# A nine-stage encoder on one core: gates of the three-layer experts by DMA, earlier gates and other bank shares in the two-layer experts, last scan step in halves

### What is the reference?

```python
def _L0_ffn_ref(...):             # stage f0, "switch": 8 experts, hidden 256, one expert a token
    probs = softmax(x @ gate_w + gate_b); idx = argmax(probs)
    kept = (position of the token among those of its expert) < C      # a running count
    y_tok = (relu(x @ w1[idx] + b1[idx]) @ w2[idx] + b2[idx]) * (prb * kept)
def _L1_ffn_ref(...):             # stage f1, "mask": 8 experts, hidden 128, best two, weight 1
    out = sum over e of mask[t, e] * (gelu(x @ W1[e] + b1[e]) @ W2[e] + b2[e])
def _L2_ffn_ref(...):             # stage f2, "probs": 6 experts of three layers of 64, best two
    h1 = relu(einsum('bsd,edh->bseh', x, w1) + b1)
    h2 = relu(einsum('bseh,ehf->bsef', h1, w2) + b2)
    expert_out = einsum('bsef,efo->bseo', h2, w3) + b3
    combined = sum(take_along_axis(expert_out, top_i) * routing_weights)
def _L3_ffn_ref(...):             # stage f3, "logits": 8 experts, hidden 128, best two by softmax
    out = einsum('ted,te->td', relu(x @ W1 + b1) @ W2 + b2, combine)
# the attention before f3: h = dA_t * h + dBx_t ; y = einsum('bds,bs->bd', h, c_t), over 16 states
```

### What does the change do?

- f2: the gates are no longer split in three and spread by matmuls. They are transposed after the fifth unit (`ROWS_AT`), stored to DRAM, and loaded back by 12 broadcasting DMAs into `gs`, from which VectorE multiplies. Third layers start one unit before the last middle layer. The first layers share one pair of banks instead of two.
- f0, f1, f3: fewer units go ahead (`EARLY` 22, 14, 16 become 16, 10, 12); in f0 and f3 the routing activation and the transposes come after fewer units. f1 and f3 have four output banks instead of two. In f0 the kept gates are stored without a copy, the probability constants come after the early units, and the bias constants in the loop's fourth turn.
- scan: of the last product GpSimd does 512 columns and VectorE the other 512; TensorE sums and VectorE multiplies by `z` in halves.

```diff
-EARLY = {"switch": 22, "mask": 14, "logits": 16}
-GATES_AFTER = {"switch": 8, "mask": 6, "logits": 10}
-ROUTED_AFTER = {"switch": 4, "mask": 8, "logits": 6}
-FIRST_COUNTED = 12
+EARLY = {"switch": 16, "mask": 10, "logits": 12}
+GATES_AFTER = {"switch": 5, "mask": 6, "logits": 8}
+ROUTED_AFTER = {"switch": 2, "mask": 8, "logits": 5}
+FIRST_COUNTED, BIAS_AT = 12, 6
...
-    if kind == "logits":
-        nc.vector.tensor_tensor(tg[:, :, 0:e2], by_tile(o1), by_tile(o2), ALU.add).then_inc(s["gates"], 1)
-        return 1
-    steps.settle(v, nc.vector.tensor_tensor(o1[:, :, :], o1[:, :, :], o2[:, :, :], ALU.add))
-
-    for part in range(3):
-        at = tg[:, :, part * e2:part * e2 + e2]
-        steps.settle(v, nc.vector.tensor_copy(r["low"][:, :, :], by_tile(o1)))
-        copied = nc.vector.tensor_copy(at, r["low"][:, :, :])
-        if part == 2:
-            copied.then_inc(s["gates"], 1)
-        else:
-            steps.settle(v, copied)
-            steps.settle(v, nc.vector.tensor_tensor(by_tile(o1), by_tile(o1), at, ALU.subtract))
+    nc.vector.tensor_tensor(tg[:, :, 0:e2], by_tile(o1), by_tile(o2), ALU.add).then_inc(s["gates"], 1)
...
-        const_bank = [chip.psum[:, n] for n in (0, 1, 2, 0, 1, 2)]
+        out_bank = [chip.psum[:, n] for n in ((0, 1) if switch else (0, 1, 2, 7))]
+        n_out = len(out_bank)
+        const_bank = [chip.psum[:, n] for n in (2, 7, 2, 7, 2, 7)]
...
-            kept = chip.gate_rows[name]
+            kept, gates = chip.gate_rows[name], cnt if switch else r["rows"]
             for c in range(NCH):
                 sp.wait_ge(s["rows_sb"], 1 if switch else c + 1)
-                sp.dma_start(kept[:, c * CH:(c + 1) * CH], r["rows"][0:e2, c * CH:(c + 1) * CH]).then_inc(s_kept[c], 16)
+                sp.dma_start(kept[:, c * CH:(c + 1) * CH], gates[0:e2, c * CH:(c + 1) * CH]).then_inc(s_kept[c], 16)
...
-                if h == 0 and q >= 2:
-                    pe.wait_ge(s["scaled"], q - 1)
+                if h == 0 and q >= n_out:
+                    pe.wait_ge(s["scaled"], q - n_out + 1)
                 pe.wait_ge(s["act"], n + 1)
                 for b in range(NB):
-                    last = nc.tensor.matmul(pa[64 * b:64 * b + 64, q % 2, 0:CH], second_w(e, h),
+                    last = nc.tensor.matmul(out_bank[q % n_out][64 * b:64 * b + 64, 0:CH], second_w(e, h),
...
-                for n in range(NCH):
-                    constant(n)
                 pe.wait_ge(s["total"], 1)
                 nc.tensor.matmul(pc[0:e2, 1, 0:1], chip.w("shift", rows=e2), cnt[:, NTOK - 1:NTOK],
                                  start=True, stop=True).then_inc(s["total"], 1)
                 for n in range(FIRST_COUNTED, early):
                     first(n)
-                pe.wait_ge(s["rows_sb"], 1)
-                for n in range(NCH, 2 * NCH):
+                pe.wait_ge(s["thr"], 1)
+                for n in range(NCH):
                     constant(n)
-                pe.wait_ge(s["const_sb"], 2 * NCH)
...
+                if switch and n == BIAS_AT:
+                    pe.wait_ge(s["rows_sb"], 1)
+                    for m in range(NCH, 2 * NCH):
+                        constant(m)
...
-                steps.settle(v, nc.vector.tensor_scalar(thr[:, :], pc[0:e2, 1, 0:1], -1.0, float(CAPACITY), ALU.mult, ALU.add))
-                steps.settle(v, nc.vector.scalar_tensor_tensor(cnt[:, :], cnt[:, :], thr[:, :], r["rows"][0:e2, :],
-                                                               ALU.is_le, ALU.mult))
-                nc.vector.tensor_copy(r["rows"][0:e2, :], cnt[:, :]).then_inc(s["rows_sb"], 1)
+                nc.vector.tensor_scalar(thr[:, :], pc[0:e2, 1, 0:1], -1.0, float(CAPACITY), ALU.mult, ALU.add).then_inc(s["thr"], 1)
+                v.wait_ge(s["thr"], 1)
+                nc.vector.scalar_tensor_tensor(cnt[:, :], cnt[:, :], thr[:, :], r["rows"][0:e2, :],
+                                               ALU.is_le, ALU.mult).then_inc(s["rows_sb"], 1)
...
+ROWS_AT = 4
...
+        gs = sb("f2gs", [128, NCH, NB, n_p, CH])
+        r = route_tiles(chip, sb, name, n_e, e2)
...
-        first_bank = [chip.psum[:, 4:6], chip.psum[:, 2:4]]
-        mid_bank = [chip.psum[:, 6:8], chip.psum[:, 0:2]]
-        gate_bank = [chip.psum[:, 2:4], chip.psum[:, 6:8]]
-        out_bank = [chip.psum[:, n] for n in (0, 1, 5)]
-        centred_in, variance_in = (2, 3, 4), (6, 7, 0)
+        router_bank = (0, 1, 5)
+        first_bank = chip.psum[:, 2:4]
+        mid_bank = [chip.psum[:, 4:6], chip.psum[:, 6:8]]
+        out_bank = [chip.psum[:, n] for n in (0, 1, 0)]
+        row_bank = [chip.psum[:, n] for n in (0, 1, 0)]
+
+        @block.sync
+        def _(sp):
+            kept = chip.gate_rows["f2"]
+            for c in range(NCH):
+                sp.wait_ge(s["rows_sb"], c + 1)
+                sp.dma_start(kept[0:e2, c * CH:(c + 1) * CH], chunk(r["rows"][0:e2], c)).then_inc(s_kept[c], 16)
+            rows = kept[0:e2, :].rearrange("(b p k) n -> k b p n", b=NB, k=2)
+            for c in range(NCH):
+                sp.wait_ge(s_kept[c], 16)
+                for k in range(2):
+                    for b in range(NB):
+                        sp.dma_start(gs[64 * k:64 * k + 64, c, b], rows[k, b, :, c * CH:(c + 1) * CH].unsqueeze(0)
+                                     .to_broadcast([64, n_p, CH])).then_inc(s_gate[c], 16)
+
+        centred_in, variance_in = (2, 3, 4), (6, 7, 5)
...
-                if u >= 2:
-                    pe.wait_ge(s["first_act"], u - 1)
+                if u:
+                    pe.wait_ge(s["first_act"], u)
                 for b in range(NB):
                     half = slice(64 * b, 64 * b + 64)
-                    nc.tensor.matmul(first_bank[u % 2][:, b, 0:CH], deep.w1[half, p].rearrange("p k n -> p (k n)"),
+                    nc.tensor.matmul(first_bank[:, b, 0:CH], deep.w1[half, p].rearrange("p k n -> p (k n)"),
...
-            def spread(u):
-
-                c, p = divmod(u, n_p)
-                if u >= 2:
-                    pe.wait_ge(s["gated"], u - 1)
-                if p == 0:
-                    pe.wait_ge(s["rows16_sb"], c + 1)
-                if u == 0:
-                    pe.wait_ge(s["rows_sb"], 1)
-                if u == 1:
-                    pe.wait_ge(s["mid_act"], n_units)
-                for b in range(NB):
-                    last = nc.tensor.matmul(gate_bank[u % 2][:, b, 0:CH], deep.sel[:, p, b].rearrange("p k n -> p (k n)"),
-                                            chunk(r["rows16"][0:k_rows], c), start=True, stop=True)
-                last.then_inc(s["spread"], 1)
...
+            def gate_rows(c):
+
+                if c == 0:
+                    pe.wait_ge(s["gates"], 1)
+                if c == 2:
+                    pe.wait_ge(s["rows_sb"], 1)
+                for j in range(3 * c, 3 * c + 3):
+                    last = nc.tensor.transpose(row_bank[c][0:e2, TT * (j % 3):TT * (j % 3) + TT], r["tg"][:, j, :],
+                                               chip.w("ident", rows=TT, cols=TT))
+                last.then_inc(s["rows"], 1)
+
             first(1)
-            for u in range(n_units - 1):
+            for u in range(n_units):
                 mid(u)
                 if u + 2 < n_units:
                     first(u + 2)
-            pe.wait_ge(s["gates"], 1)
-            pe.wait_ge(s["first_act"], n_units)
-            for j in range(NT):
-                last = nc.tensor.transpose(pb[0:k_rows, j // 3, TT * (j % 3):TT * (j % 3) + TT], r["tg"][:, j, :],
-                                           chip.w("ident", rows=TT, cols=TT))
-                if j % 3 == 2:
-                    last.then_inc(s["rows"], 1)
-            mid(n_units - 1)
-            pe.wait_ge(s["sel"], NB)
-            spread(0)
-            pe.wait_ge(s["mid_act"], n_units - 1)
-            third_bias(0)
-            spread(1)
-            pe.wait_ge(s["w3"], 2)
-            for u in range(n_units):
+                if u == ROWS_AT:
+                    gate_rows(0)
+                    gate_rows(1)
+                if u == ROWS_AT + 1:
+                    gate_rows(2)
+                if u == ROWS_AT + 2:
+                    pe.wait_ge(s["rows_sb"], NCH)
+                    third_bias(0)
+                    third_bias(1)
+                    pe.wait_ge(s["w3"], 2)
+                if u == n_units - 2:
+                    third(0)
+            for u in range(1, n_units):
+                if u == 2 * n_p:
+                    third_bias(2)
                 third(u)
...
             def gate(u):
-                v.wait_ge(s["spread"], u + 1)
+                c, p = divmod(u, n_p)
+                if p == 0:
+                    v.wait_ge(s_gate[c], 64)
                 v.wait_ge(s["mid_act"], u + 1)
                 if u >= 2:
                     v.wait_ge(s["third"], u - 1)
-                nc.vector.tensor_tensor(hg[:, u % 2], h2[:, u], gate_bank[u % 2][:, :, 0:CH], ALU.mult).then_inc(s["gated"], 1)
```

(118 more changed lines are left out.)

11 lines of the change are left out of this document (removed).

### Where does the old version spend its time?

How to read it: one execution, slowest core, us unless ns; L and a number is a source line. 1 busy time by engine, 2 the same in 40 slices (tenths; PEclk the granted TensorE clock), 3 DMA queues, 4 the chain that set the end, 5 groups by cost and what they waited for, 6 DMA issues and landing times. The chain is left out here.

```text
span 566.9 us, 6249 instructions
## 1 busy us (share of the span) xinstructions
PE 472.1 (83%) x2008; PEld 222.9 (39%) x2008; DVE 316.3 (56%) x446; ACT 277.4 (49%) x393; POOL 131.0 (23%) x100
## 2 busy tenths in 40 slices
PE   3989999998899898787999976577776877798895
PEld 2355544443464442334543533122222332354331
DVE  0052440245535435573337579899996999646254
ACT  1074577550362761613570695465552655175830
POOL 0000100000000048100200002566662666300077
PEclk9999889998999999995999999699997999998999
DMA  8920009300000192200000200000000000000391
GB/s 285 420 89 1 1 9 215 80 1 0 2 0 1 42 212 50 99 0 0 1 1 0 76 0 0 0 1 0 0 0 1 0 0 0 0 1 1 88 217 35
DMA packets 13153, 27.33 MB, mean 48 GB/s; under 512 B 1392, under 2 KB 11392, under 8 KB 12232
## 3 DMA queue, kind: packets, MB, share of 16 engines
q1 hardware_dynamic: 12732, 26.94, 16.7%
q10 hardware_dynamic: 396, 0.07, 0.1%
HBM read 26.28 MB, written 0.72 MB: 48 GB/s over the span
## 5 line engine op out<-in xcount | busy, mean ns | idle before, releaser
L1727 POOL TENSOR_TENSOR a3pr<-a3hst,a3cs 128x1024 f32<-128x1024 f32 x32 | 75.3, 2354 | 51.7 <-DVE a3hst L1805 36.4
L1556 PE MATMUL psum<-a3pr,small 128*128 128x512 f32 x128 | 63.3, 617 | 24.0 <-POOL a3pr L1727 24.0
L1805 DVE TENSOR_TENSOR_SCAN a3hst<-a3da,a3h,psum 128x1024 f32<-128x1024 f32 x32 | 75.1, 2347 | 4.2 <-DVE psum L1801 0.2
L1679 ACT ACTIVATE a3cs<-psum 128x1024 f32<-128x1024 f32 x32 | 32.7, 1023 | 46.2 <-POOL a3pr L1727 34.0
L860 POOL TENSOR_TENSOR h<-h,f1ge 128x342 f32<-128x342 f32 x24 | 20.4, 850 | 140.7 <-DVE f1ge L903 138.0
L215 ACT ACTIVATE sq<-psum 128x342 f32<-128x342 f32 x30 | 13.6, 455 | 74.2 <-PE psum L164 72.7
L820 ACT ACTIVATE f0hs<-psum,f0slab 128x684 f32<-128x684 f32 x48 | 37.8, 828 | 21.7 <-PE psum L737 21.6
L199 PE MATMUL psum<-small 128*128 128x342 f32 x134 | 43.2, 462 | 1.4 <-PEq L665 1.4
L1556 PEld LDWEIGHTS psum<-a3pr,small 128*128 128x128 f32 x128 | 21.9, 189 | 55.3 <-POOL a3pr L1727 39.6
L1801 DVE TENSOR_TENSOR psum<-a3u,psum 128x1024 f32<-128x1024 f32 x32 | 38.7, 1209 | 5.1 <-PE psum L1540 4.7
L737 PE MATMUL psum<-xl,f0slab 64*128 64x342 f32 x192 | 38.2, 517 | 2.5 <-ACT f0hs L820 1.2
(11 more groups left out here) (337 smaller groups left out, 772.9 us busy)
## 6 DMA issues: line engine op xcount, KB each, us to landing
f0gs<-f_gate_rows SPq DMA_DIRECT2D x10, 342.0 KB, 9.2
f1gs<-f_gate_rows SPq DMA_DIRECT2D x10, 342.0 KB, 9.7
f3gs<-f_gate_rows SPq DMA_DIRECT2D x10, 342.0 KB, 9.3
xt<-x_dram SPq DMA_DIRECT2D x2, 1152.0 KB, 8.3
f0slab<-f_slab_dram SPq DMA_DIRECT2D x1, 1804.0 KB, 18.8
xt<-x_dram SPq DMA_DIRECT2D x2, 896.0 KB, 12.4
f2slab<-f_slab_dram SPq DMA_DIRECT2D x1, 1350.0 KB, 5.6
f1slab<-f_slab_dram SPq DMA_DIRECT2D x1, 1032.0 KB, 24.1
```

Source lines behind the costliest of these rows:

```text
L1556: last = nc.tensor.matmul(y_bank[:, half], chip.w("ident"), pr[:, k, 512 * half:512 * half + 512], start=False, stop=False, skip_group_che ...
L1679: nc.scalar.activation(cs[:, k], c_at, ACT.Copy).then_inc(s["c_sb"], 1)
L1727: nc.gpsimd.tensor_tensor(pr[:, k], hst[:, k], cs[:, k], ALU.mult).then_inc(s["prod"], 1)
L1805: nc.vector.tensor_tensor_scan(hst[:, k], da[:, k], b_at[k], h0[:, b, bass.ds(2 * i + k, 1)], ALU.mult, ALU.add).then_inc(s["scan"], 1)
```

### What were the times without the change?

| what | value |
|---|---|
| time, median of 3 (lowest to highest) | 570.93 us (570.61 to 571.52) |
| time of the profiled execution, and its span | 568.65 us, 566.9 us |
| busy: PE, DVE, ACT, POOL | 472.1 (83%), 316.3 (56%), 277.4 (49%), 131.0 us (23%) |
| mean granted TensorE clock, share of full | 0.956 |
| DMA over the whole span | 27.33 MB, mean 48 GB/s |
| first layers of f0, f1 and f3: one eviction by ACT (L820) | 828 ns |
| gates of f0, f1, f3: loads of 342 KB, issue to landing | 9.2, 9.7, 9.3 us (medians) |
| stage f2: first router matmul, last residual add of VectorE (L1438) | begins 274.36, begins 312.09 us |
| end of scan: output projection on PE (L1589) | begins 489.67 us |

### What did the forecast say?

Stages run in series, so savings were summed per stage, with f0 bound by TensorE: 2.2 + 2.2 + 0.8 + 1.1 - 3.4 = 2.9 us saved, 568.0 us, range 563.5 to 571.5.

### Faster or slower?

New time over old: 0.9942, so faster.

| | before | after |
|---|---|---|
| median of 9 runs (lowest to highest) | 570.61 us (568.61 to 571.52) | 567.27 us (564.67 to 569.93) |
| ratio, 95% interval | | 0.9942, 0.9918 to 0.9967 |
| profiled execution: time, span, mean granted clock | 568.65, 566.9 us, 0.956 | 569.93, 567.9 us, 0.939 |

The account below looks back on a forecast made before the run.

Parts of the forecast that it names:

- the 6.3 us summed: Forecast gains outside f2: 2.2 us in f3, 2.2 in f1, 0.8 in f0, 1.1 at the scan's end.
- the 3.4: f2: its last third layer, ended at 312.05 before, would end near 315.4, 3.4 us lost.
- The gates by DMA: f2: 3.15 MB of gates at 212 to 217 GB/s take about 14.7 us; the stage loses 3.4 us.
- the 37.6 of the forecast: f2: last chunk's gates usable 37.6 us after the stage's start, with data flowing from about 297 to 312.
- not 3.4: f2: after the loads, three gating products of 0.87 us and the last third layer of 0.80 follow.
- a way for the time to end higher: f2's loads slower or later, idle TensorE loses clock for the next stage, f1 and f3 wait: 573 us; slower 0.15.
- f1 and f3: Four fewer early units, four results moved from tail to loop: each stage 2.2 us shorter, if gates land in time.
- The end of the scan: Last product took 2.35 us on GpSimd; half of it now on the path: 1.1 us saved.
- the order behind stays: Scan's end: what follows the last product keeps its order; part of the 1.1 us term.
- f0: Six fewer units at the wasteful early pace, less new waits for two constant banks: about 0.8 us saved.
- The first half of the prediction's sentence: f0: the stage is bound by TensorE, whose work stays; the sentence goes on to about 0.8 us saved.

### Why was the prediction right, and where its terms were off?

**The main cause.** The change gained in the two-layer stages and at the end of the scan, and gave most of it back in the three-layer stage. With that stage alone put back, the kernel took 560.85 us (0.9821 of before, 0.9783 to 0.9859); with it, 567.27 us. With that stage alone changed, the kernel took 576.46 us against 571.05 (1.0119, 1.0080 to 1.0158). Two kernels, from both sides, thus put its loss at 5.4 to 6.4 us by the medians, 6.8 to 6.9 by the ratios. The forecast of 568.0 us came within 0.7 us of the measurement, but that closeness is luck: the gains came out larger than the 6.3 us summed (9.6 us with the three-layer stage put back), the loss larger than the 3.4, and the two errors cancelled.

**The gates by DMA: right in sign and cause, about half the size.** The prediction said that 3.15 MB of gates would flow as fast as in the other stages, 212 to 217 GB/s, and be there some 15 us after the start, later than the matmuls had spread them. With a third of the bytes in as many loads, the stage fell from 51.0 to 44.6 us, against 44.1 before, so the bytes are the cause. What failed is the size of that term, in two steps. First, counted from the stage's start, the last chunk could be used at 40.0 us (312.94 - 272.96), not at the 37.6 of the forecast: 2.3 us. The loads did reach the forecast rate, 210 GB/s from 300 to 311 us, but moved only 110 GB/s in their first 4 us, which by these two rates cost an estimated 1.9 us; why they start slowly, no run shows. Second, from there to the last residual add it took 4.7 us, not 3.4: the third layers ran at the lower clock, 12 matmuls in 3.69 us. The two parts make up the 3.5 us by which the stage's 6.9 exceed the forecast.

The clock has two levels, 1.2 and 2.4 GHz. It fell twice in the new stage, where it was granted in full (1.00) all through the old one. The first fall came while TensorE idled 6.53 us for the first gates, and a matmul group of 1.42 us took 2.34 us behind the wait (granted 0.51 from 304.0 to 307.3). The second came when TensorE had been busy 5.0 of 6.7 us at the full clock (granted 0.53 from 314.0 to 317.6); why, no run shows. The prediction had named such a drop only as a way for the time to end higher, at the next stage; it happened within f2.

Of this the Trainium skill, "TensorE: Matmul & The Clock Gate", section "HAM oscillation — how this bites in real kernels", says that waits for DMA between short bursts of matmuls let the clock fall, so that each burst starts slow; the trace agrees for the first fall, with 1.42 and 2.34 us for the same four matmuls.

**f1 and f3: right for what it counted.** The prediction counted four early units of 0.9 us less, and four results moved from a tail of 0.985 us into a loop of 1.325 us: 2.2 us in each stage. With these two stages alone changed and two output banks kept, f1 and f3 were 2.27 and 2.2 us shorter in the trace, and the kernel 4.2 us by its ratio (0.9926, 0.9902 to 0.9950). The gates came in time but for one wait of 1.7 us in f1. What the prediction left out is what four output banks do at the end of f1: TensorE gets to the next norm earlier, and ScalarE is free when the last chunk comes, worth 0.7 us in the traces at the full clock (f1 took 44.76 and 44.85 us with four banks, 45.58 with two). At a granted clock of 0.93 and 0.94, f1 took 46.56 and 46.14 us with four banks, so the whole change's own trace hides this gain; and by the times, 563.89 us with four banks and 566.01 with two, the intervals overlap.

**The end of the scan: 1.1 us foreseen, 1.4 found, for partly another reason.** From the last state's scan on VectorE to the first output projection it took 6.73 to 6.74 us in the five traces with the old scan and 6.16 in the three with the new one; the stretch from there to f3 fell from 29.89 to between 29.09 and 29.10. That is 0.6 and 0.8 us. Two steps of the forecast failed here. The half product on GpSimd was to take half of 2.35 us; it took 1.77, of which 1.13 came after VectorE's half had ended, and VectorE's next product, of sixteen elements, took 1.23 us instead of 0.15 and ended with GpSimd's. That looks as if the two engines took turns rather than worked side by side; the three traces with the new scan all show it, but no run tests it. And "the order behind stays" did not hold: multiplying by `z` in halves lets the output projections run on in 2.53 us to the next layer's first matmul (494.59 to 497.12), where they took 3.33 (489.67 to 493.00). No run changed the end of the scan alone.

**f0: 0.8 us foreseen, at most 0.2 found.** With f0 alone changed the kernel took 569.48 us against 571.05 (0.9976, 0.9937 to 1.0015), too wide to tell. But at the same clock granted over the stage, f0 took 86.76 to 86.90 us changed and 86.90 unchanged (0.94), 85.56 changed and 85.74 unchanged (0.96). The first half of the prediction's sentence, that TensorE holds this stage and its work stays, is what the traces show; TensorE was busy 80.3 of the 86.9 us before.

**What stays open.** With f2 put back, the medians differ by 9.6 us. The two profiled executions lie only 6.1 us apart (spans of 566.9 and 560.8), and the stages account for that: 3.1 us in f1, 1.9 in f3, 1.4 at the end of the scan, nothing in f0. But the profiled execution was the slowest of its kernel's four (562.81 us; the others 559.33 to 561.77), so what made the others faster is in no trace. Unchanged stages vary by a microsecond or more between traces with the granted clock, and one trace a kernel can't average that out.

### What carries over to other kernels?

Before gates are moved from TensorE to DMA, count the broadcast bytes and divide by the rate that the same kind of load shows over a full slice, then add the wait ahead of the first and behind the last byte, and a slow start: here 3.15 MB kept the last chunk waiting until 19.2 us after the first issue, where matmuls had spread all gates of the stage in 11.5 us, interleaved with their use. Where a queue runs in order, look for an instruction that waits for a DMA ahead of work that is ready: here TensorE idled 6.53 us with a middle layer ready behind the wait, and its clock fell; no run moved that layer ahead, so what it would have saved is not shown. How far a pipeline runs ahead is worth no more than the wait it covers: each unit ahead cost 0.90 us and saved 0.34 later (a result at 0.985 us in the tail instead of 1.325 in the loop), so 10 and 12 units, which still covered the gates' loads but for one wait, beat 14 and 16. And compare stages between traces only at the same granted clock: f0, 86.76 to 86.90 us at 0.94 whether changed or not, took 85.56 and 85.74 at 0.96.
